# One and a half projection chunks a step, x1's transposes two steps behind, and exponentials ahead of the evictions, in a gated cross-attention block

## The chip, the core and the metric

The kernel runs on one core of a Trainium2 chip. The metric is the device time of one execution in microseconds; the figure for a kernel is the median of its runs. The engines are TensorE (PE; its weight loads are PEld), VectorE (DVE), ScalarE (ACT), GpSimd (POOL) and SyncE (SP, which here only issues DMAs). Each engine runs its own instructions in the order in which they were written; semaphores order them against each other.

## The reference, cut to what matters

x has 32 batches of 128 tokens by 256 features, in float32; ctx has the same shape and is both key and value. There are 16 heads of 16 features.

```python
def reference(x, ctx, g_xattn, g_ffn, wq, bq, wk, bk, wv, bv, wo, bo, wf):
    q = layernorm(x) @ wq.T + bq          # [32, 128, 256], 16 heads of 16
    k = ctx @ wk.T + bk
    v = ctx @ wv.T + bv
    # the arrays' leading axes are (batch, head)
    a = softmax(q @ k.T / sqrt(16)) @ v
    x = x + tanh(g_xattn) * (a @ wo.T + bo)
    s = max(mean(abs(wf)), 1e-5)
    wt = clip(round(wf / s), -1, 1) * s   # ternary weight
    return x + tanh(g_ffn) * (layernorm(x) @ wt.T)
```

In the code, heads are read out of memory in an order that makes the attention of one token a small product over its 16 heads; the projected q, k and v therefore go to DRAM and come back in another order, and so does the attention's output.

## The kernel before

Everything is a software pipeline over the 32 batches (tiles of 128 tokens). Each engine runs `step(s)` for s = 0, 1, 2, ...; in a step, a stage works on tile s minus the stage's entry in `LAG` (line 25): first layer norm 0, `turn` 1, `project` 5, `score` 13, `value` 14, `out` 19, `x1t` and `ffn` 20. There are STEPS = 32 + 20 = 52 steps. The order of work on an engine is that of the code in its `step`.

In a step, TensorE does in this order: `scores` (32 small products for one tile), `values` (32 small products for the tile before, which need its exponentials), `turn` (four transposes of the normalised x and of ctx), `x1t` (two transposes of the second layer norm's output x1n, which must be ready: wait on `x1n_ready`), `out` (four products of the attention output with wo), the first chunk of the projection, `turn_probs` (two transposes of the shifted scores), a second chunk if there is one, and `ffn` (four products).

The projection works on groups of four tiles: six chunks (two each for q, k and v) of six matmuls each, two halves of the contraction (`kc`) by three terms (`PARTS`: the high and low parts of values that were split in two). `CHUNKS` (line 27) says which chunks the four steps of a group do: two, two, one and one. Two PSUM banks take turns (`p_proj[i % 2]`); a chunk waits until the chunk two before it has been kept (`nat_ready`).

ScalarE keeps a chunk (`keep_chunk`, line 423: bank to `nat` with a bias) and issues the DMA that writes it to DRAM. In a step it copies the high part of the turned tile (`xc_hi`), then that of x1's transposes (`x1_hi`), keeps the first chunk, does the two exponentials (line 475) as soon as `turn_probs` is done, and keeps the second chunk.

VectorE in a step: the final addition of the ffn (line 555), the first layer norm's statistics, the row maximum and its subtraction (569, 573), the division of the values (580, 583), a 32x32 block transpose of them into `attn_t` (593), the low part of the turned tile (`xc_lo`, 599), the low part of x1's transposes (`x1_lo`, 604), x1 itself (610) and the second statistics (615, 617). `turn_probs` waits for `x1_lo` of the same step, since both use the bank `p_tx`. GpSimd does the elementwise part of both layer norms (341 to 348) and one addition (354).

SP issues DMAs in its own order (lines 287 to 309). In the step in which a group's four attention outputs are complete (17, 21, 25, ...), it first issues `read_v` (line 260) for a later group, which waits until the last chunk of the group just projected (chunk 5, projected the step before) has been written to DRAM, and then `write_attn` (line 270). In the next step it issues `read_attn` (275), which waits until that write has landed. In the step after that, `out` of the group's first tile waits for what `read_attn` brought (`attn_loaded`). Below, out(0) is `out` of tile 0 in step 19, out(20) that of tile 20 in step 39, out(28) that of tile 28 in step 47.

Of the kernel before, what the change touches and what calls it, by code (L numbers as in the profile page):

```python
# [24 lines left out]
LAG = dict(ln1=0, turn=1, project=5, score=13, value=14, out=19, x1t=20, ffn=20)  # L25

CHUNKS = ((0, 1), (2, 3), (4,), (5,))
# [3 lines left out]
SLOTS = 26  # L31


def gated_block(nc, x, ctx, g_xattn, g_ffn, wq, bq, wk, bk, wv, bv, wo, bo, wf, out, q_dram, k_dram, v_dram,
# [13 lines left out]
    with ExitStack() as es:  # L48
# [150 lines left out]
        def begun(s, stage):  # L199
            return max(0, min(NT, s - LAG[stage] + 1))  # L200

# [184 lines left out]
        def _(act):  # L386
# [54 lines left out]
            def step(s):  # L441
                t = at(s, "turn")
# [13 lines left out]
                o = at(s, "x1t")  # L456
                if o is not None:
                    act.wait_ge(x1_turned, o + 1)
                    if o >= 2:
                        act.wait_ge(ffn_done, o - 1)  # L460
                    act.activation(x1_t[:, o % 2, 0, :], p_x1t, ACT.Copy).then_inc(x1_hi, 1)  # L461
                n = at(s, "project")
                chunks = () if n is None else CHUNKS[n % GROUP]
                for c in chunks[:1]:
                    keep_chunk(n // GROUP, c)
# [12 lines left out]
                for c in chunks[1:]:  # L478
                    keep_chunk(n // GROUP, c)
# [15 lines left out]
        def _(dve):  # L495
# [55 lines left out]
            def step(s):  # L551
# [25 lines left out]
                if v is not None:  # L577
# [7 lines left out]
                                      ALU.mult).then_inc(attn_kept, 1)  # L585
                    g = v // GROUP
# [14 lines left out]
                o = at(s, "x1t")  # L601
                if o is not None:
                    dve.wait_ge(x1_hi, o + 1)
                    dve.tensor_tensor(x1_t[:, o % 2, 1, :], p_x1t, x1_t[:, o % 2, 0, :].bitcast(F32),  # L604
                                      ALU.subtract).then_inc(x1_lo, 1)
# [35 lines left out]
        def _(pe):  # L641
# [65 lines left out]
            def project(g, c):  # L707
                i = 6 * g + c
                if g == 0 and c % KC == 0:
                    pe.wait_ge(w_ready, c + KC)  # L710
                if c == 0:
                    pe.wait_ge(xc_lo, GROUP * (g + 1))
                if i >= 2:
                    pe.wait_ge(nat_ready, i - 1)
                w, src = ((wq_t, 0), (wk_t, KC), (wv_t, KC))[c // KC]
                o = c % KC * P
                for kc in range(KC):
                    for ws, ms in PARTS:
                        last = pe.matmul(p_proj[i % 2][:, :], w[:, ws, kc, o:o + P], xc_t[:, g % 2, ms, src + kc, :],  # L719
                                         start=(kc == 0 and (ws, ms) == PARTS[0]),  # L720
                                         stop=(kc == KC - 1 and (ws, ms) == PARTS[-1]))
                last.then_inc(projected, 1)

            def step(s):
# [4 lines left out]
                if v is not None:  # L729
                    values(v)  # L730
                t = at(s, "turn")
# [13 lines left out]
                o = at(s, "x1t")  # L745
                if o is not None:
                    pe.wait_ge(x1n_ready, o + 1)
                    if o >= 1:
                        pe.wait_ge(x1_lo, o)
                    if begun(s - 1, "score") > 0:  # L750
                        pe.wait_ge(exp_done, 2 * begun(s - 1, "score"))
                    for kc in range(KC):
                        last = pe.transpose(p_x1t[:, kc * L:(kc + 1) * L], x1n[:, o % 2, kc * P:kc * P + P], ident[:, :])  # L753
                    last.then_inc(x1_turned, 1)
# [13 lines left out]
                for c in chunks[:1]:  # L768
                    project(n // GROUP, c)
                if e is not None:  # L770
                    turn_probs(s, e)
                for c in chunks[1:]:
                    project(n // GROUP, c)
# [56 lines left out]
```

## Time and profile before

| | us |
|---|---|
| median of 3 runs | 282.56 |
| lowest, highest | 280.95, 282.57 |
| the profiled execution, its own time | 280.6 |
| its span (first to last instruction) | 278.9 |
| PE busy | 231.7 (83% of the span) |
| DVE busy | 178.2 (64%) |
| POOL busy | 134.0 (48%) |
| ACT busy | 97.3 (35%) |

The rows that follow later come from one profiled execution. Times are microseconds from the span's start. "Idle before" is how long the engine had stood still before an instruction, with the instruction or DMA that ended the wait. Start to start, two rows of a timeline give the time that a piece of work took up on its engine, since matmuls are pipelined and overlap.

### The profile page before, as it was taken

The numbers are of one execution on the slowest core, as the hardware profiler recorded it, in microseconds if no ns is written. First come the engines' busy times: TensorE is split into PE (matmuls) and PEld (weight loads), VectorE is DVE, ScalarE is ACT, GpSimd is POOL, SyncE is SP. The second block draws the span as 40 slices with busy tenths as digits, with TensorE's granted clock in tenths as the row PEclk, the third lists the DMA queues.
The fourth block names the chain that finished last, engine by engine and source line by source line (L and its number), as shares of the span: only waits on it lengthen the run. The fifth ranks groups of instructions, "written<-read, shape, count | busy, mean of one in ns | idle before, by whom it ended". The sixth has DMA issues, their size and how long they took to land. (4 is left out here: it accounts for less than half of the span.)

```text
span 278.9 us, 7564 instructions
## 1 busy us (share of the span) xinstructions
PE 231.7 (83%) x2870; PEld 187.9 (67%) x2870; DVE 178.2 (64%) x448; ACT 97.3 (35%) x186; POOL 134.0 (48%) x302
## 2 busy tenths in 40 slices
PE   1597876998897999999999999999886998764652
PEld 1385764886776788778877887788765776643441
DVE  4567586565565866886688667556675778753341
ACT  4355346444442444434433443333321212210100
POOL 7654737423524565565555553433433363534521
PEclk9999599999999999999999999999999799996675
DMA  7569679897697978788977966694965024151001
GB/s 250 128 229 246 183 190 291 230 260 187 178 259 216 217 227 218 194 198 229 242 186 153 259 151 169 158 258 99 210 155 169 21 101 109 40 167 34 28 19 38
DMA packets 89060, 48.09 MB, mean 172 GB/s; under 512 B 71232, under 2 KB 84928, under 8 KB 89024
## 3 DMA queue, kind: packets, MB, share of 16 engines
q1 hardware_dynamic: 38272, 34.23, 43.6%
q10 hardware_dynamic: 50752, 13.37, 21.4%
q8 instruction: 23, 0.38, 0.6%
q14 instruction: 13, 0.11, 0.1%
HBM read 26.61 MB, written 20.97 MB: 171 GB/s over the span
## 5 line engine op out<-in xcount | busy, mean ns | idle before, releaser
L341 POOL TENSOR_SCALAR ln_c<-mv 128x1 f32<-128x1 f32 x64 | 14.5, 226 | 120.1 <-DVE mv L617 85.0
L438 ACT ACTIVATE nat<-p_proj,bias_col 128x512 f32<-128x512 f32 x48 | 33.6, 700 | 44.2 <-PE p_proj L719 44.0
L699 PE MATMUL p_value<-v_z,probs_t 128*32 128x68 f32 x1024 | 36.4, 294 | 6.2 <-ACT probs_t L475 6.2
L343 POOL TENSOR_TENSOR ln_c<-ln_c,neg_half 128x1 f32<-128x1 f32 x64 | 36.4, 568 | 5.3
L763 PE MATMUL p_out<-wo_t,attn_in 128*128 128x256 f32 x128 | 35.4, 402 | 3.2 <-DMA attn_in<-scratch_attn 3.2
L667 PE MATMUL p_score<-k_z,q_z 128*32 128x64 f32 x1024 | 37.0, 297 | 0.0
L475 ACT ACTIVATE probs_t<-p_tx,half_bias 128x256 f32<-128x256 f32 x64 | 26.9, 472 | 26.2 <-PE p_tx L682 13.9
L699 PEld LDWEIGHTS p_value<-v_z,probs_t 128*32 128x32 f32 x1024 | 29.4, 125 | 9.6 <-ACT probs_t L475 9.6
L449 ACT ACTIVATE xc_t<-p_tr 128x512 fp32r<-128x512 f32 x30 | 17.9, 597 | 44.7 <-PE p_tr L743 43.3
L667 PEld LDWEIGHTS p_score<-k_z,q_z 128*32 128x32 f32 x1024 | 28.5, 143 | 5.6 <-issue 2.5
L461 ACT ACTIVATE x_t<-p_tx 128x256 fp32r<-128x256 f32 x32 | 12.2, 382 | 53.3 <-PE p_tx L753 53.3
L555 DVE SCALAR_TENSOR_TENSOR x_all<-p_ffn,scal,x_all 128x256 f32<-128x256 f32 x32 | 15.4, 482 | 20.8 <-PE p_ffn L781 20.2
L719 PE MATMUL p_proj<-xc_t,wv_t 128*128 128x512 f32 x96 | 28.5, 434 | 0.0
L599 DVE TENSOR_TENSOR xc_t<-p_tr,xc_t 128x512 fp32r<-128x512 f32 x30 | 20.3, 677 | 11.0 <-ACT xc_t L449 11.0
L781 PE MATMUL p_ffn<-wf_t,x_t 128*128 128x256 f32 x128 | 26.2, 333 | 1.2 <-DVE x_t L604 0.9
L569 DVE TENSOR_REDUCE row_max<-p_score 128x16 f32<-128x256 f32 x32 | 13.6, 425 | 21.2 <-PE p_score L667 20.3
L763 PEld LDWEIGHTS p_out<-wo_t,attn_in 128*128 128x128 f32 x128 | 23.0, 201 | 5.7 <-DMA attn_in<-scratch_attn 3.7
L719 PE MATMUL p_proj<-xc_t,wq_t 128*128 128x512 f32 x96 | 26.1, 412 | 0.0
L719 PE MATMUL p_proj<-xc_t,wk_t 128*128 128x512 f32 x96 | 25.9, 410 | 0.0
L753 PE MATMUL p_tx<-ident,x1n 128*128 128x128 f32 x64 | 14.1, 303 | 13.8 <-POOL x1n L348 13.6
L743 PE MATMUL p_tr<-ident,xn 128*128 128x128 f32 x60 | 14.3, 323 | 12.6 <-POOL xn L348 12.6
L781 PEld LDWEIGHTS p_ffn<-wf_t,x_t 128*128 128x128 f32 x128 | 21.0, 219 | 4.2 <-DVE x_t L604 3.2
(83 smaller groups left out, 358.7 us busy)
## 6 DMA issues: line engine op xcount, KB each, us to landing
x_all<-in_x SPq DMA_DIRECT2D x32, 128.0 KB, 3.2
scratch_q<-nat ACTq DMA_DIRECT2D x16, 256.0 KB, 4.0
scratch_k<-nat ACTq DMA_DIRECT2D x16, 256.0 KB, 3.4
q_z<-scratch_q SPq DMA_DIRECT2D x16, 256.0 KB, 4.1
scratch_v<-nat ACTq DMA_DIRECT2D x16, 256.0 KB, 3.5
k_z<-scratch_k SPq DMA_DIRECT2D x64, 64.0 KB, 3.2
v_z<-scratch_v SPq DMA_DIRECT2D x32, 128.0 KB, 2.7
scratch_attn<-attn_t SPq DMA_DIRECT2D x8, 512.0 KB, 3.4
```

What stands on the lines that cost most here:

```text
L341: nc.gpsimd.tensor_scalar(c[:, 0:1], mv[:, slot, 1:2], LN_EPS, None, ALU.add).then_inc(chain, 1)
L343: nc.gpsimd.tensor_tensor(c[:, 1:2], c[:, 0:1], neg_half[:, :], ALU.pow).then_inc(chain, 1)
L438: act.activation(to, src, ACT.Identity, bias=bias_col[:, c:c + 1]).then_inc(nat_ready, 1)
L449: act.activation(xc_t[:, g % 2, 0, :, o:o + L], tr_bank(t)[:, :].rearrange("p (b l) -> p b l", b=2 * KC), ACT.Copy).then_inc(xc_hi, 1)
L475: act.activation(probs_t[:, e % 2, :, half, :], p_turn.rearrange("p (k i) -> p k i", i=HEADS), ACT.Exp, bias=half_bias[:, half:half + 1]). ...
L555: dve.scalar_tensor_tensor(out=x_all[:, f % SLOTS, :], in0=p_ffn[:, 0:D], scalar=scal[:, 4:5], in1=x_all[:, f % SLOTS, :], op0=ALU.mult, o ...
L599: dve.tensor_tensor(xc_t[:, g % 2, 1, :, o:o + L], tr_bank(t)[:, :].rearrange("p (b l) -> p b l", b=2 * KC), xc_t[:, g % 2, 0, :, o:o + L] ...
L667: last = pe.matmul(cols[32 * sq:32 * sq + 32, s2, sl, :, :], q_z[:, g % 2, :, :, :].rearrange("p a i r -> p (a i) r")[:, :, r], k_z[:, g % ...
L699: last = pe.matmul(cells[32 * sq:32 * sq + 32, s2, a, :, :], probs_t[:, v % 2, 8 * s2 + 2 * sq + a, :, :].rearrange("p x i -> p (x i)"), v ...
L719: last = pe.matmul(p_proj[i % 2][:, :], w[:, ws, kc, o:o + P], xc_t[:, g % 2, ms, src + kc, :], start=(kc == 0 and (ws, ms) == PARTS[0]), ...
L763: last = pe.matmul(p_out[:, 0:D], attn_in[:, g % 2, kc, q * P:q * P + P], wo_t[:, kc * D:(kc + 1) * D], start=(kc == 0), stop=(kc == KC - 1))
L781: last = pe.matmul(p_ffn[:, 0:D], x1_t[:, f % 2, part, kc * L:(kc + 1) * L], wf_t[:, kc * D:(kc + 1) * D], start=(kc + part == 0), stop=(k ...
```

## The change

`CHUNKS` now names pieces (chunk, first half, end half). The four steps of a group do: chunk 0 and half of 1; the rest of 1 and chunk 2; chunk 3 and half of 4; the rest of 4 and chunk 5. The first piece stands before `turn_probs`, the second after it, as before. A chunk that is complete is kept by ScalarE in the step that completes it, after the exponentials. `x1t` and `ffn` move from 20 to 21 steps behind, so there is one step more (53), and x_all has 27 slots instead of 26. On TensorE `x1t` now stands ahead of `turn`; on ScalarE `x1_hi` stands first in the step; on VectorE `x1_lo` stands ahead of the block transpose (593).

```diff
@@ -22,13 +22,14 @@
-LAG = dict(ln1=0, turn=1, project=5, score=13, value=14, out=19, x1t=20, ffn=20)
-
-CHUNKS = ((0, 1), (2, 3), (4,), (5,))
+LAG = dict(ln1=0, turn=1, project=5, score=13, value=14, out=19, x1t=21, ffn=21)
+
+
+CHUNKS = (((0, 0, 2), (1, 0, 1)), ((1, 1, 2), (2, 0, 2)), ((3, 0, 2), (4, 0, 1)), ((4, 1, 2), (5, 0, 2)))
-SLOTS = 26
+SLOTS = 27
...
@@ -439,6 +440,12 @@
             def step(s):
+                o = at(s, "x1t")
+                if o is not None:
+                    act.wait_ge(x1_turned, o + 1)
+                    if o >= 2:
+                        act.wait_ge(ffn_done, o - 1)
+                    act.activation(x1_t[:, o % 2, 0, :], p_x1t, ACT.Copy).then_inc(x1_hi, 1)
                 t = at(s, "turn")
                 if t is not None:
...
@@ -453,16 +460,8 @@
-                o = at(s, "x1t")
-                if o is not None:
-                    act.wait_ge(x1_turned, o + 1)
-                    if o >= 2:
-                        act.wait_ge(ffn_done, o - 1)
-                    act.activation(x1_t[:, o % 2, 0, :], p_x1t, ACT.Copy).then_inc(x1_hi, 1)
                 n = at(s, "project")
-                chunks = () if n is None else CHUNKS[n % GROUP]
-                for c in chunks[:1]:
-                    keep_chunk(n // GROUP, c)
+                chunks = () if n is None else [c for c, _, end in CHUNKS[n % GROUP] if end == KC]
...
-                for c in chunks[1:]:
+                for c in chunks:
                     keep_chunk(n // GROUP, c)
...
@@ -583,6 +582,12 @@
                     dve.tensor_tensor(attn[:, :].rearrange("p (k d) -> p k d", d=HD), out3[:, :, 0:HD],
                                       recip[:, :].rearrange("p (k a) -> p k a", a=1).to_broadcast([P, 16, HD]),
                                       ALU.mult).then_inc(attn_kept, 1)
+                o = at(s, "x1t")
+                if o is not None:
+                    dve.wait_ge(x1_hi, o + 1)
+                    dve.tensor_tensor(x1_t[:, o % 2, 1, :], p_x1t, x1_t[:, o % 2, 0, :].bitcast(F32),
+                                      ALU.subtract).then_inc(x1_lo, 1)
+                if v is not None:
...
@@ -598,11 +603,6 @@
-                o = at(s, "x1t")
-                if o is not None:
-                    dve.wait_ge(x1_hi, o + 1)
-                    dve.tensor_tensor(x1_t[:, o % 2, 1, :], p_x1t, x1_t[:, o % 2, 0, :].bitcast(F32),
-                                      ALU.subtract).then_inc(x1_lo, 1)
...
@@ -704,22 +704,23 @@
-            def project(g, c):
+            def project(g, c, first=0, end=KC):
...
-                if i >= 2:
+                if i >= 2 and first == 0:
                     pe.wait_ge(nat_ready, i - 1)
...
-                for kc in range(KC):
+                for kc in range(first, end):
...
-                last.then_inc(projected, 1)
+                if end == KC:
+                    last.then_inc(projected, 1)
...
@@ -728,6 +729,16 @@
                 if v is not None:
                     values(v)
+                o = at(s, "x1t")
+                if o is not None:
+                    pe.wait_ge(x1n_ready, o + 1)
+                    if o >= 1:
+                        pe.wait_ge(x1_lo, o)
+                    if begun(s - 1, "score") > 0:
+                        pe.wait_ge(exp_done, 2 * begun(s - 1, "score"))
+                    for kc in range(KC):
+                        last = pe.transpose(p_x1t[:, kc * L:(kc + 1) * L], x1n[:, o % 2, kc * P:kc * P + P], ident[:, :])
+                    last.then_inc(x1_turned, 1)
                 t = at(s, "turn")
                 if t is not None:
...
@@ -742,16 +753,6 @@
-                o = at(s, "x1t")
-                if o is not None:
-                    pe.wait_ge(x1n_ready, o + 1)
-                    if o >= 1:
-                        pe.wait_ge(x1_lo, o)
-                    if begun(s - 1, "score") > 0:
-                        pe.wait_ge(exp_done, 2 * begun(s - 1, "score"))
-                    for kc in range(KC):
-                        last = pe.transpose(p_x1t[:, kc * L:(kc + 1) * L], x1n[:, o % 2, kc * P:kc * P + P], ident[:, :])
-                    last.then_inc(x1_turned, 1)
...
@@ -765,12 +766,12 @@
                 n = at(s, "project")
                 chunks = () if n is None else CHUNKS[n % GROUP]
-                for c in chunks[:1]:
-                    project(n // GROUP, c)
+                for c, first, end in chunks[:1]:
+                    project(n // GROUP, c, first, end)
                 if e is not None:
                     turn_probs(s, e)
-                for c in chunks[1:]:
-                    project(n // GROUP, c)
+                for c, first, end in chunks[1:]:
+                    project(n // GROUP, c, first, end)
```

## Rows read from the trace of the kernel before

**Rows 1.** Windows: us, PE, PEld, DVE, ACT, POOL busy (xcount), PEclk, DMA share, GB/s

```profile
48.69:200.15 151.46, 145.04 (x2024) 120.54 (x2023) 102.27 (x263) 60.97 (x120) 72.14 (x165) 1.00 0.80 205
200.15:242.21 42.06, 35.09 (x610) 27.90 (x609) 31.59 (x81) 10.77 (x27) 18.38 (x41) 0.96 0.39 103
242.21:278.90 36.69, 19.16 (x98) 13.99 (x98) 13.89 (x36) 2.69 (x7) 14.44 (x32) 0.69 0.18 58
```

**Rows 2.** Waits of PE over the span: us in total, times, longest us

```profile
PE p_tx L753 <- POOL x1n L348: 13.6, 7, 2.4
...
PE p_value L699 <- ACT probs_t L475: 6.2, 13, 0.9
PE p_tx L682 <- DVE x_t L604: 3.7, 7, 0.6
PE p_out L763 <- DMA attn_in<-scratch_attn: 3.2, 2, 2.2
```

**Rows 3.** Timeline of PE, steps 26 to 29: start, us, instruction [idle before <-releaser]

```profile
128.65 1.16 PE L667 MATMUL p_score<-k_z,q_z 128*32 128x64 f32 x32
...
135.82 1.16 PE L667 MATMUL p_score<-k_z,q_z 128*32 128x64 f32 x32
...
141.60 1.15 PE L667 MATMUL p_score<-k_z,q_z 128*32 128x64 f32 x32
143.11 1.13 PE L699 MATMUL p_value<-v_z,probs_t 128*32 128x68 f32 x32 [0.35 <-ACT probs_t L475]
...
147.92 1.15 PE L667 MATMUL p_score<-k_z,q_z 128*32 128x64 f32 x32
```

**Rows 4.** Timeline of PE: scores of steps 17 and 19, and out(0)

```profile
68.46 1.16 PE L667 MATMUL p_score<-k_z,q_z 128*32 128x64 f32 x32
...
80.73 1.15 PE L667 MATMUL p_score<-k_z,q_z 128*32 128x64 f32 x32
...
84.44 1.13 PE L763 MATMUL p_out<-wo_t,attn_in 128*128 128x256 f32 x4 [1.02 <-DMA attn_in<-scratch_attn]
```

**Rows 5.** Timeline of ACT, step 16: chunk 5 kept, its DMA issued, the two exponentials

```profile
68.35 0.71 ACT L438 ACTIVATE nat<-p_proj,bias_col 128x512 f32<-128x512 f32 x1 [0.79 <-PE p_proj L719]
69.09 0.38 ACTq L420 DMA_DIRECT2D scratch_v<-nat  x1
69.57 0.84 ACT L475 ACTIVATE probs_t<-p_tx,half_bias 128x256 f32<-128x256 f32 x2 [0.51 <-ACT nat L438]
```

**Rows 6.** Timeline of SP: read_v, write_attn and read_attn for out(0), read_attn for out(20)

```profile
73.47 1.72 SPq L267 DMA_DIRECT2D v_z<-scratch_v  x4
75.23 0.42 SPq L272 DMA_DIRECT2D scratch_attn<-attn_t  x1
79.38 1.65 SPq L280 DMA_DIRECT2D attn_in<-scratch_attn  x2
...
210.78 1.25 SPq L280 DMA_DIRECT2D attn_in<-scratch_attn  x2
```

**Rows 7.** Timelines of PE (out(20)) and of DVE (step 39)

```profile
215.03 1.64 PE L763 MATMUL p_out<-wo_t,attn_in 128*128 128x256 f32 x4 [2.22 <-DMA attn_in<-scratch_attn]
...
213.14 0.62 DVE L593 STREAM_TRANSPOSE attn_t<-attn 128x256 f32<-128x256 f32 x1
213.61 0.40 DVE L604 TENSOR_TENSOR x_t<-p_tx,x_t 128x256 fp32r<-128x256 f32 x1
```

**Rows 8.** Timeline of PE, the last steps

```profile
263.10 0.69 PE L753 MATMUL p_tx<-ident,x1n 128*128 128x128 f32 x2 [1.96 <-POOL x1n L348]
...
264.94 1.42 PE L781 MATMUL p_ffn<-wf_t,x_t 128*128 128x256 f32 x4
268.74 0.44 PE L753 MATMUL p_tx<-ident,x1n 128*128 128x128 f32 x2 [2.39 <-POOL x1n L348]
...
270.12 1.22 PE L781 MATMUL p_ffn<-wf_t,x_t 128*128 128x256 f32 x4
273.29 0.69 PE L753 MATMUL p_tx<-ident,x1n 128*128 128x128 f32 x2 [1.95 <-POOL x1n L348]
```

## The prediction

> **What bounds the kernel now.** I read the windows of the profile first, by stage, then TensorE's waits, then the timelines of PE, DVE, ACT and SP where those waits stand. The startup ends at 48.69 us, where the first scores start. From there to the last projection (steps 13 to 36) the kernel takes 151.5 us with PE busy for 145.0 of them; the steps without a projection (37 to 44) take 42.1 us with 35.1 busy; the last seven steps (45 to 51) take 36.7 us with 19.2 busy, at a granted clock of 0.69 [rows 1]. So the long stage is bound by PE itself, the last one is not, and the question is which of PE's waits fall in each.
>
> PE waits 13.6 us for x1n, all in the last stage; 6.2 us for exponentials, in 13 places; 3.7 us for x1_lo, seven times in the steps without a projection; and 3.2 us for attention outputs that come back from DRAM, twice [rows 2]. The steady steps show what an exponential costs. Step 26 (two chunks) takes 7.17 us and step 27 (one chunk) 5.78; step 28, also one chunk, takes 6.32, for its values wait 0.35 us for probs_t, and the stop costs about 0.19 more than the idle time, since matmuls no longer overlap [rows 3]. Every step that follows a one-chunk step has that wait; those that follow a two-chunk step have none. The reason is on ACT: a chunk is kept (0.71 us) and its DMA issued (0.38 us) ahead of the two exponentials (0.84 us) [rows 5], and a one-chunk step has only ffn and scores on PE to cover this.
>
> **The pieces, and exponentials first: 7.5 us.** A chunk is worth 7.17 - 5.78 = 1.39 us of PE, half of one 0.70 [rows 3]. The same matmuls are issued, so four steps keep their sum; every step becomes about 6.48 us. After the change, from `turn_probs` to the next values PE has at least half a chunk (0.70) and the scores (143.11 - 141.60 = 1.51 start to start, 0.97 without the wait and what it costs [rows 3]), and in most steps ffn as well; ACT has only the exponentials, 0.84 us [rows 5]. So the wait goes. Of the 13, the last two (steps 37 and 45) lie outside this stage; at about 0.4 each that leaves 6.2 - 0.8 = 5.4 us idle, plus 11 x 0.19 = 2.1: 7.5 us. If something else were late here (DVE is busy 102 of 151 us [rows 1], and `turn_probs` comes 0.70 us earlier in half of the steps), nothing of this would be gained. I take the whole, since x1_lo, which `turn_probs` also waits for, is moved ahead of the block transpose and its input is a step older.
>
> **What is late next: the attention's way through DRAM.** Chunk 5 used to be projected first in its step and kept before the exponentials; now it is projected after `turn_probs` and kept behind the exponentials and chunk 4. Its DMA was issued at 69.09, 0.63 us after the scores of step 17 [rows 4, 5]. Now, counted from `turn_probs`, ACT does the exponentials, keeps chunk 4, issues its DMA and keeps chunk 5, 0.84 + 0.71 + 0.38 + 0.71 = 2.64 us, while PE needs 1.39 us for chunk 5 before the next scores: the issue comes 1.25 us after those scores, about 1.5 with the gaps between the instructions, so 0.6 to 0.9 us later than before; I take 0.9. Behind this write stand, on SP, read_v, which waits for it, then `write_attn`, then `read_attn` and everything SP issues after that. For out(0): read_v at 73.47, the write at 75.23, the read at 79.38, the landing about 84.40 [rows 4, 6]: 15.9 us after the scores of step 17, and 16.8 with the 0.9. PE will be ready earlier: steps 17 and 18 took 80.73 - 68.46 = 12.27 us [rows 4]; without a wait of 0.9 [rows 2] and its 0.2, and without two half chunks, 9.8; without its wait out starts 84.44 - 1.02 - 80.73 = 2.7 us into its step: 12.5. So out(0) waits 4.3 us instead of 1.0: a cost of 3.3. For the next four groups PE needs 2 x 6.48 + 2.7 = 15.7 us. Their way takes 14 to 17 us by the same sum (the write took 4.15 us to land at out(0), the read 5.0; at out(20) the read took 4.25 [rows 4, 6, 7]). Bounds for the four together: nothing, and 6 us (1.5 each); I take 1.2, since later loads of x and ctx end and the way becomes shorter.
>
> The row shows SP issuing `write_attn` the moment read_v is out, though it has nothing to do with v [rows 6]. The Trainium skill, "DMA: Bandwidth & Descriptors", section "Anatomy of one DMA", says that a semaphore wait happens on the issuing sequencer before dispatch; this is the rule that speaks against the change, and the row agrees. The page's fit there (given for the other issuing path), 2.0 us + bytes/436e3, gives an estimate of 3.2 us for the 512 KB write and 2.6 for each 256 KB read; by it out(0) would wait some 3.4 us less, the middle groups not at all, and the sum would come to about 263. The rows' landings are longer, and I go by them.
>
> The new places of x1t on PE and of x1_hi on ACT cost nothing: they stay in their step, and what they push back, turn and its low part, is wanted a step later at the earliest; without that cover it would be the 0.40 us of x1_lo [rows 7] in a step. POOL's second normalisation now waits for an x1t of its own step, but PE does that one ahead of the out on which POOL depends anyway. The 27th slot of x_all takes no time. One x1t (0.44 [rows 8]) and one ffn leave this stage for the step added at the end; I count 0.5. **Steps 13 to 36: -7.5 + 3.3 + 1.2 - 0.5 = -3.5 us.**
>
> **Steps 37 to 44: -1.5 us.** `turn_probs` waits for x1_lo, which stands behind the block transpose: 213.14 to 213.61, 0.47 us [rows 7]. With x1_lo first, the loop x1_lo, turn_probs, ffn, scores, maximum, division, x1_lo is 0.47 shorter in each step. But out(20), in step 39, waits for its read already (2.22 us [rows 7]), so what steps 37 and 38 save is swallowed, and the way starts 0.9 us later for the same reason. That leaves five steps: -2.35 + 0.9.
>
> **Steps 45 to 52: -8.8 us.** Now x1t of a tile follows its out by one step, so out, x1, statistics, POOL's normalisation and x1t run in a line: 4.55 us (268.74 to 273.29) or 5.64 (263.10 to 268.74) a step [rows 8]. Two steps behind, two tiles share that line: 2.3 to 2.8 us a step, if no engine needs more. PE's own work in a step is 270.12 + 1.22 - 268.74 = 2.6 us where half of it still had the higher clock, 264.94 + 1.42 - 263.10 = 3.3 where it was slow throughout [rows 8]. There is one step more: seven steps lie between the x1t of step 45 and the last x1t; at 2.6 each, 18.2. Besides, out(28) in step 47 waits for its attention output, which leaves DVE some 3 us into the stage (values 1.13 [rows 3], division, x1_lo, transpose); a write of 4.15 and a read of 4.25 [rows 6, 7] put it at 11.4, where PE comes at 1.1 + 2 x 2.6 + 0.3 = 6.6. With the DMA queues nearly idle here (share 0.18 [rows 1]) I take 3 us of wait instead of 4.8. With 1.1 ahead of the first x1t and 278.9 - 273.29 = 5.6 behind the last [rows 1, 8] the stage takes 1.1 + 18.2 + 3 + 5.6 = 27.9 instead of 36.7. Bounds: 24 (2.3 a step, 1 us of wait) and 33 (3.3 a step, 3 us), so -13 to -4.
>
> **Startup: nothing, bounds -0.7 and +0.7.** Half a chunk is moved from the steps that come before VectorE's setup work to those after it; either it fills a wait or it comes at the end, right before the first scores (0.70 [rows 3]).
>
> **Sum.** -3.5 - 1.5 - 8.8 = -13.8: a span of 265.1 and, with the 1.7 us around the span, 266.8 us against the profiled execution's 280.6. The median of the runs shown is 2.0 us above that execution; taken from it the sum gives 268.8. Two of the three runs lie at 282.6 and one at 281.0, beside the profiled one; I name 267.5, between the two.
>
> **Rivals.** (1) The way through DRAM is no slower than today, because the writes of q, k and v are spread out more evenly: out(0) and out(20) wait no longer than now. That gives back 3.3 + 1.2 in the long stage and 0.9 + 0.9 (the second is what steps 37 and 38 save) after it: 261. For it: the same bytes in all. Against it: chunk 5's new place on PE and on ACT. Chance 0.16, from 255 to 263.5. (2) The way binds in every group: at a DMA share of 0.80 [rows 1] the write and the read each land 1 us later. Each of the four middle groups then waits up to 2 us more, out(0) and out(20) too: 12 us at most, half of it the likeliest: 273.5. For it: the landings of 4.15 and 5.0 at out(0) [rows 4, 6]. Against it: two groups have 1 to 2 us to spare by my sum. Chance 0.17, from 271 to 281. (3) The wait for exponentials is replaced by one for DVE (the shifted scores or x1_lo, wanted 0.70 us earlier in half of the steps), and the long stage loses its gain: 267.5 + 7.5 = 275. Against it: DVE has a third of that stage idle [rows 1]. Chance 0.05. (4) Slower: the same way through DRAM, at `read_attn` behind `write_attn` behind read_v. It decides once each of six groups takes 13.8 / 6 = 2.3 us more than I count, which is about 18 us after the scores in the middle groups; at 19 us the kernel ends near 287. For it: SP also holds back loads and stores behind these waits. Against it: the longest way seen is 15.9 us. Chance 0.05, from 279.7. The forecast itself, 263.5 to 271: 0.57.
>
> Measurement of this kernel can tell about 1% (279.7 to 285.4 is no change). Faster by more: all of the forecast, (1) and (3) and all but 0.02 of (2): 0.93. Within: that 0.02 and 0.02 of (4): 0.04. Slower: 0.03. The range that should hold the time 8 times in 10 takes the forecast, half of (1) and the nearer two thirds of (2) and (3): 261 to 275.
>
> **What would show it.** In the profile after: no wait of L699 for probs_t in steps 14 to 36, and steady steps of equal length near 6.5 us; out(0) with an idle time of about 4.3 us and out(20) with about 4.5, both released by a DMA; scores of step 21 only some 0.5 us earlier after the first scores than before; no wait of L682 for x1_lo; x1t in the last steps some 2.6 us apart, and one wait of some 3 us at out(28). The prediction is wrong if the middle groups' outs wait too, if out(0) doesn't, or if the last steps stay near 4.5 us because POOL or the lower clock binds them.

## The result, and the profile after

The changed kernel takes 274.26 us (median of 4 runs, 271.28 to 275.92) where the kernel before, run beside it, takes 282.56 (4 runs, 280.95 to 283.58): a ratio of 0.968, with a 95% interval of 0.958 to 0.977. Here and below, medians and ranges are of all runs, and ratios leave out runs more than 1.5% above the fastest of the same kernel. The kernel is faster, and the time lies inside the range of 261 to 275, 0.7 us from its end and 6.8 us above the 267.5 that was named. The profiled execution took 271.28 us, with a span of 269.5.

The windows of the profile after, cut at the same events as [rows 1] (first scores, scores of step 37, values of step 45), with the same columns:

```profile
0.00:48.17 48.17, 30.98 (x142) 24.12 (x142) 30.77 (x71) 22.71 (x33) 29.02 (x66) 0.96 0.79 216
48.17:202.25 154.08, 146.85 (x2018) 123.39 (x2017) 101.24 (x260) 61.03 (x120) 72.53 (x166) 0.97 0.77 200
202.25:242.45 40.20, 34.95 (x610) 28.39 (x609) 30.35 (x81) 10.54 (x25) 17.52 (x38) 0.92 0.41 114
242.45:269.50 27.05, 17.09 (x104) 12.53 (x104) 14.15 (x38) 3.08 (x8) 14.71 (x33) 0.82 0.26 83
```

| stage | before | after | difference | forecast |
|---|---|---|---|---|
| startup | 48.69 | 48.17 | -0.5 | 0 |
| steps 13 to 36 | 151.46 | 154.08 | **+2.6** | -3.5 |
| steps 37 to 44 | 42.06 | 40.20 | -1.9 | -1.5 |
| steps 45 to 52 | 36.69 | 27.05 | -9.6 | -8.8 |

One stage is out of line: the longest became longer. TensorE was busy for 1.8 us more, at a granted clock that fell from 1.00 to 0.97, and idle for 0.8 us more (154.08 - 146.85 against 151.46 - 145.04). TensorE's waits over the span, against [rows 2]:

```profile
PE p_out L764 <- DMA attn_in<-scratch_attn: 14.0, 4, 4.1
...
PE p_tx L740 <- POOL x1n L349: 1.7, 3, 0.6
PE p_tx L682 <- DVE x_t L588: 1.1, 7, 0.2
...
PE p_value L699 <- ACT probs_t L474: 0.4, 1, 0.4
```

The three waits that the change was to remove fell from 13.6, 6.2 and 3.7 us to 1.7, 0.4 and 1.1; the one that the prediction said would take their place, the attention output out of DRAM, grew from 3.2 us to 14.0. It stands in four places, out(0), out(8), out(20) and out(28), and the timeline of PE shows the two in the long stage, out(0) and out(8):

```profile
83.57 2.08 PE L764 MATMUL p_out<-wo_t,attn_in 128*128 128x256 f32 x4 [4.07 <-DMA attn_in<-scratch_attn]
85.08 3.12 PE L719 MATMUL p_proj<-xc_t,wk_t 128*128 128x512 f32 x6
...
89.53 1.15 PE L667 MATMUL p_score<-k_z,q_z 128*32 128x64 f32 x32
...
140.25 2.05 PE L764 MATMUL p_out<-wo_t,attn_in 128*128 128x256 f32 x4 [3.15 <-DMA attn_in<-scratch_attn]
```

Out(0) itself takes 2.08 us where it took 1.13 [rows 4]. From its start to the scores of step 20 pass 5.96 us. The windows of the same execution say why (columns as in [rows 1]):

```profile
82.00:84.00 2.00, 0.43 (x1) 0.43 (x2) 0.00 (x0) 0.00 (x0) 0.00 (x0) 0.57 1.18 329
84.00:86.00 2.00, 2.00 (x6) 1.54 (x6) 0.32 (x1) 0.00 (x0) 0.00 (x0) 0.50 0.65 209
86.00:88.00 2.00, 2.00 (x6) 1.42 (x5) 1.28 (x5) 0.00 (x0) 0.88 (x3) 0.50 0.00 0
...
140.00:142.00 2.00, 1.75 (x5) 1.47 (x5) 0.00 (x0) 0.00 (x0) 0.00 (x0) 0.58 0.26 87
```

After the idle time the granted clock is 0.50, the lower of its two levels (0.57 and 0.58 in the two windows that hold the start of an out), and half of the matmuls' speed is gone for some 5 us after out(0). Step 27, with out(8), takes 11.51 us where its neighbours take 6.48.

The chain of work that ended last, around these two places (start, length, what), shows the way of the attention:

```profile
68.34 4.09 DMA scratch_v<-nat
...
74.39 5.34 DMA scratch_attn<-attn_t
80.17 3.36 DMA attn_in<-scratch_attn
83.57 2.08 PE p_out L764 x4
...
122.21 4.62 DMA scratch_v<-nat
...
129.71 4.39 DMA scratch_attn<-attn_t
134.54 5.67 DMA attn_in<-scratch_attn
140.25 2.05 PE p_out L764 x4
```

The order is the one foretold: a write of v (chunk 5), read_v behind it, then the attention's write, its read, out. Chunk 5's DMA is issued at 68.34, 1.40 us after the scores of step 17 (66.94); before it was 0.63. SP's timeline at the same two places shows what the attention's write (L273) stands behind:

```profile
72.46 1.89 SPq L268 DMA_DIRECT2D v_z<-scratch_v  x4
74.39 0.42 SPq L273 DMA_DIRECT2D scratch_attn<-attn_t  x1
...
126.85 2.82 SPq L268 DMA_DIRECT2D v_z<-scratch_v  x4
129.71 0.42 SPq L273 DMA_DIRECT2D scratch_attn<-attn_t  x1
```

It stands behind a wait, SP's for chunk 5's write, and behind the issuing of read_v's four loads, 1.89 and 2.82 us. VectorE has `attn_t` complete 3.9 us after the scores of the group's step (3.6 in out(0)'s group), and the write leaves after 6.0 to 8.5. In the four middle groups the issuing is the larger part of this delay, 1.7 to 2.9 of 2.1 to 4.6 us; in out(20)'s group the two parts are equal, and in out(0)'s SP waited only 0.3 us for chunk 5 and was issuing other loads until then. The last stage, by the timeline of PE, against [rows 8]:

```profile
243.51 0.44 PE L740 MATMUL p_tx<-ident,x1n 128*128 128x128 f32 x2
...
251.88 2.08 PE L764 MATMUL p_out<-wo_t,attn_in 128*128 128x256 f32 x4 [3.08 <-DMA attn_in<-scratch_attn]
...
259.96 0.44 PE L740 MATMUL p_tx<-ident,x1n 128*128 128x128 f32 x2 [0.55 <-POOL x1n L349]
...
262.64 0.44 PE L740 MATMUL p_tx<-ident,x1n 128*128 128x128 f32 x2 [0.57 <-POOL x1n L349]
...
264.62 0.44 PE L740 MATMUL p_tx<-ident,x1n 128*128 128x128 f32 x2
```

The x1t are 2.0 to 2.7 us apart at the end, where they were 4.55 and 5.64.

### The profile page after: what moved, and what is told of

Same layout as the page of the kernel before. It is cut to its first block, busy times and chain, and to the rows that moved or that the text cites. A ratio compares the mean times of both kernels' runs of the same rounds, so it can differ in the third digit from the quotient of the medians.

```text
span 269.5 us, 7563 instructions
## 1 busy us (share of the span) xinstructions
PE 229.9 (85%) x2870; PEld 188.4 (70%) x2870; DVE 176.5 (66%) x448; ACT 97.3 (36%) x186; POOL 133.8 (50%) x302
## 4 chain that ended last, share of the span: by engine, by line
PE 57%; DMA 18%; DVE 7%; POOL 5%; ACT 4%; issue 4%; SPq 3%; ACTq 0%; POOLq 0%; DVEq 0%
PE p_proj L719 16%; PE p_score L667 9%; PE p_value L699 8%; PE p_out L764 8%; DMA scratch_attn<-attn_t 6%; DMA attn_in<-scratch_attn 6%; DMA scratch_v<-nat 5%; PE p_ffn L782 4%; PE p_tr L754 4%; PE p_tx L740 3%; PE p_tx L682 3%; SPq L268 2%; DMA x_all<-in_x 2%; POOL ln_c L344 2%; ACT nat L439 1%
## 5 line engine op out<-in xcount | busy, mean ns | idle before, releaser
L764 PE MATMUL p_out<-wo_t,attn_in 128*128 128x256 f32 x128 | 37.9, 423 | 14.0 <-DMA attn_in<-scratch_attn 14.0
L764 PEld LDWEIGHTS p_out<-wo_t,attn_in 128*128 128x128 f32 x128 | 24.3, 211 | 17.4 <-DMA attn_in<-scratch_attn 15.0
L699 PEld LDWEIGHTS p_value<-v_z,probs_t 128*32 128x32 f32 x1024 | 30.9, 127 | 0.6 <-ACT probs_t L474 0.6
L719 PE MATMUL p_proj<-xc_t,wk_t 128*128 128x512 f32 x96 | 29.6, 449 | 0.0
L719 PE MATMUL p_proj<-xc_t,wq_t 128*128 128x512 f32 x96 | 29.0, 430 | 0.0
L568 DVE TENSOR_REDUCE row_max<-p_score 128x16 f32<-128x256 f32 x32 | 13.6, 424 | 21.8 <-PE p_score L667 21.1
L610 DVE SCALAR_TENSOR_TENSOR x_all<-p_out,gates_t,x_all 128x256 f32<-128x256 f32 x32 | 14.3, 447 | 18.0 <-PE p_out L764 18.0
L782 PE MATMUL p_ffn<-wf_t,x_t 128*128 128x256 f32 x128 | 22.9, 303 | 2.4 <-DVE x_t L588 2.3
L754 PE MATMUL p_tr<-ident,xn 128*128 128x128 f32 x60 | 13.1, 302 | 12.9 <-POOL xn L349 12.9
L782 PEld LDWEIGHTS p_ffn<-wf_t,x_t 128*128 128x128 f32 x128 | 19.4, 198 | 6.2 <-DVE x_t L588 4.5
```

Source lines behind the costliest of these rows:

```text
L699: last = pe.matmul(cells[32 * sq:32 * sq + 32, s2, a, :, :], probs_t[:, v % 2, 8 * s2 + 2 * sq + a, :, :].rearrange("p x i -> p (x i)"), v ...
L754: last = pe.transpose(tr_bank(t)[:, i * L:(i + 1) * L], src, ident[:, :])
L764: last = pe.matmul(p_out[:, 0:D], attn_in[:, g % 2, kc, q * P:q * P + P], wo_t[:, kc * D:(kc + 1) * D], start=(kc == 0), stop=(kc == KC - 1))
L782: last = pe.matmul(p_ffn[:, 0:D], x1_t[:, f % 2, part, kc * L:(kc + 1) * L], wf_t[:, kc * D:(kc + 1) * D], start=(kc + part == 0), stop=(k ...
```

## The experiments

Two theories of the lost 6 us in the long stage. A: the attention's way, held up on SP by read_v, decides; without it the change is worth some 10 us more at least. B: something else (the pieces themselves, DMA load in general, DVE) makes the outs late, and SP's order matters little. Of the eleven runs below, the first eight change one thing each, in the kernel before, in the changed kernel or in one of the experiments ahead of it; the last three are repeats. All ratios are to the kernel before on the same chip (its medians there: 283.08 for the first four, 282.47 for the next four, 283.85 for the last three).

**1. SP issues `write_attn` ahead of read_v, in the changed kernel.**

```diff
-                if n >= GROUP and n % GROUP == 0 and n // GROUP <= NG:
-                    read_v(n // GROUP - 1)
                 if 0 <= a < NT and a % GROUP == GROUP - 1:
                     write_attn(a // GROUP)
+                if n >= GROUP and n % GROUP == 0 and n // GROUP <= NG:
+                    read_v(n // GROUP - 1)
```

> The changed kernel with one edit on SP: in its step, write_attn is issued ahead of read_v, so the attention output no longer waits for chunk 5's write to land. Theory A (the SP order: the way of the attention output through DRAM is late because it stands behind read_v's wait): the write of out(0)'s group goes out about 4 us after the scores of step 17 instead of 7.5; out(0) waits 0 to 1.5 us instead of 4.07, out(8) not at all instead of 3.15, out(20) under 1 us instead of 3.73; with the clock kept up after them (some 2 to 2.5 us each) the kernel gains 10 to 16 us on 274.3: 258 to 264. Theory B (the DMA queues: the transfers land late whatever the order): the reads land within 1 us of where they do now; 271 to 274.

Measured: 259.89 us (258.17 to 261.17), ratio 0.921 [0.913, 0.928]. SP's timeline around out(0), and out(0) on PE:

```profile
73.75 0.43 SPq L273 DMA_DIRECT2D scratch_attn<-attn_t  x1
74.90 1.88 SPq L268 DMA_DIRECT2D v_z<-scratch_v  x4
77.16 1.10 SPq L281 DMA_DIRECT2D attn_in<-scratch_attn  x2
```

```profile
83.18 1.13 PE L764 MATMUL p_out<-wo_t,attn_in 128*128 128x256 f32 x4 [1.60 <-DMA attn_in<-scratch_attn]
```

Counted from the scores of the group's step, the write leaves after 4.72 us here (73.75 - 69.03) and after 3.9 in the other five groups; in the changed kernel it was 6.0 to 8.5. The middle outs no longer wait, out(0) waits 1.60 and keeps its clock. Window for window the long stage takes 143.94 us instead of 154.08. Step 19 takes 7.64 instead of 12.72 and step 27 takes 6.47 instead of 11.51: these two make up the whole 10.1. From out(0) to the scores of step 20 it is 3.35 us at the full clock, against 5.96: the clock alone cost 2.6. Theory A holds; B would have left the outs late. The swap takes away both read_v's wait and the issuing of its loads ahead of the write, so it doesn't tell the two apart; by SP's timeline the issuing is the larger in the middle groups.

**2. The same swap in the kernel before.**

> The kernel before with the same edit on SP. Theory A: only its own two waits go (1.02 us at out(0), 2.22 at out(20) with about 1.1 of lower clock): 277 to 279.5 against 282.6, so the edit is worth 3 to 5 us here and several times that in the changed kernel; the pieces made the way late. Theory B: 282 to 283.

Measured: 279.05 us (278.11 to 280.32), ratio 0.989 [0.982, 0.997]; no out waits any more, and the saving, whose interval lies just clear of no change, is about that of the two waits of [rows 2]. By the ratios the same swap is worth 3 us there (0.011 x 283) and 13 in the changed kernel ((0.968 - 0.921) x 283; 11 by the second measurement of the latter, below): the change had used up the slack that hid read_v. Before, TensorE reached the outs of tiles 4, 8 and 12 17.6 us after the scores of the group's step, and in the changed kernel it is ready for them after 15.7, while chunk 5's DMA leaves 0.8 to 1.3 us later.

**3. x1's transposes one step behind again, as before, the rest changed.**

```diff
-LAG = dict(ln1=0, turn=1, project=5, score=13, value=14, out=19, x1t=21, ffn=21)
+LAG = dict(ln1=0, turn=1, project=5, score=13, value=14, out=19, x1t=20, ffn=20)
```

> The changed kernel with x1t and ffn 20 steps behind, as before. Theory A (the gain of the change comes from the last stage, by the second step of distance, and its loss from the way through DRAM): the last stage takes 36 to 37 us again instead of 27.05; the steps without a projection 4.6 to 4.8 instead of 4.31, since x1n is late again; in all 282 to 285, no faster than before. Rival (the gain is that of the exponentials and the pieces): at most 2 us slower than the changed kernel, 274 to 276.

Measured: 283.57 us (280.17 to 287.3), ratio 1.000 [0.995, 1.006]. PE's waits:

```profile
PE p_tx L740 <- POOL x1n L349: 17.8, 14, 2.4
...
PE p_out L764 <- DMA attn_in<-scratch_attn: 7.5, 3, 4.0
```

The last stage is back at 38.9 us. So with SP's order as it is, the lag is all of the change's gain, and the other parts together are worth nothing: what they save they lose at out. Here out(8) does not wait; the one middle out that does is out(12), for 1.19 us.

**4. Whole chunks, exponentials first, x1t two behind.**

```diff
-CHUNKS = (((0, 0, 2), (1, 0, 1)), ((1, 1, 2), (2, 0, 2)), ((3, 0, 2), (4, 0, 1)), ((4, 1, 2), (5, 0, 2)))
+CHUNKS = (((0, 0, 2), (1, 0, 2)), ((2, 0, 2), (3, 0, 2)), ((4, 0, 2),), ((5, 0, 2),))
```

> The changed kernel with whole chunks again (two, two, one, one), all kept after the exponentials. Theory A (exponentials first is enough; the pieces only shorten the two steps in which the attention output is under way): out(0) waits about 3 us instead of 4.07, out(8) under 2; values wait 0 to 0.3 us for exponentials in the three one-chunk steps without ffn; 268 to 273, so no slower than the changed kernel. Rival (it takes the equal steps to cover the exponentials): values wait 0.3 to 0.9 in 12 steps again, 277 to 281.

Measured: 270.7 us (268.87 to 271.44), ratio 0.958 [0.949, 0.967]. The exponentials' wait does not come back either (0.5 us, once), and four steady steps take 7.17 + 7.17 + 5.78 + 5.78 = 25.9 us, as the changed kernel's 4 x 6.475. The pieces even out the steps and save nothing beside the order on ACT, which is enough to remove the wait. The way still binds at both ends:

```profile
87.14 2.07 PE L764 MATMUL p_out<-wo_t,attn_in 128*128 128x256 f32 x4 [4.02 <-DMA attn_in<-scratch_attn]
...
215.94 2.08 PE L764 MATMUL p_out<-wo_t,attn_in 128*128 128x256 f32 x4 [5.61 <-DMA attn_in<-scratch_attn]
```

**5. Experiments 4 and 1 together.**

> The changed kernel with whole chunks (two, two, one, one; all kept after the exponentials) and with write_attn ahead of read_v on SP. Theory (the pieces are worth nothing once the exponentials come first; the two-chunk steps give the attention output 1.4 us more on its way): steady groups of four steps take 25.9 us as with the pieces; out(0) waits under 0.5 us instead of 1.60, out(20) and out(28) as with the write first alone; 256.5 to 260, about 1 us below the kernel with the write first alone (259.9). Rival (the pieces matter for throughput): 2 us or more above it.

Measured: 259.9 us (259.45 to 262.18), ratio 0.924 [0.918, 0.930], the same as experiment 1; the microsecond that whole chunks were expected to gain on it did not show. With SP's order mended the pieces are worth nothing in either direction. These two are the best versions found: 22 to 23 us below the kernel before.

**6. The changed kernel, but a chunk that is complete before `turn_probs` is kept ahead of the exponentials.** Chunk 4 then no longer stands between the exponentials and chunk 5.

```diff
-                chunks = () if n is None else [c for c, _, end in CHUNKS[n % GROUP] if end == KC]
+                pieces = () if n is None else CHUNKS[n % GROUP]
+                for c in [c for c, _, end in pieces[:1] if end == KC]:
+                    keep_chunk(n // GROUP, c)
+                chunks = [c for c, _, end in pieces[1:] if end == KC]
```

> The changed kernel, but a chunk that is complete before turn_probs is kept ahead of the exponentials again. Theory (pieces and exponentials first do the same job twice: half a chunk more on PE after turn_probs is cover enough): values wait for exponentials at most 0.4 us, in a few steps without ffn; the long way of the attention output stays, since chunk 5 still comes last; 272 to 276, like the changed kernel. Rival (the order on ACT is what removes the waits): 0.3 us or more in 12 steps or more, 279 or above.

Measured: 268.94 us (267.49 to 270.33), ratio 0.953 [0.946, 0.960], below what either theory had put. In each step one chunk is now kept ahead of the exponentials, as in the kernel before, and still the old wait did not come back, except for 0.2 us in some early steps: half a chunk more on PE behind `turn_probs` covers it. So the pieces alone nearly remove the wait, as the order alone does in experiment 4; either is enough. The middle outs wait little. In the timeline of PE, out(8) and out(16):

```profile
140.25 1.13 PE L767 MATMUL p_out<-wo_t,attn_in 128*128 128x256 f32 x4 [0.29 <-DMA attn_in<-scratch_attn]
...
191.34 1.13 PE L767 MATMUL p_out<-wo_t,attn_in 128*128 128x256 f32 x4 [0.33 <-DMA attn_in<-scratch_attn]
```

Chunk 5's DMA leaves 0.7 to 1.2 us after the scores instead of 0.9 to 1.4, but these 0.2 to 0.3 us are not the 2.9 us by which out(8)'s wait is shorter: in its group chunk 5's write landed in 3.8 instead of 4.6 us, and SP issued read_v in 1.7 us instead of 2.8. This asked for a third theory, M: the middle groups are marginal. A few tenths at the head of the way, or the luck of one landing, decide whether an out waits, and once it waits 3 us the clock makes it 5.

**7. Experiment 1 with x1_lo behind the block transpose, as before.** The edit moves the five lines of x1_lo in DVE's step back behind `dve.transpose`.

> The kernel with write_attn ahead of read_v, with x1_lo behind the block transpose on VectorE as before. Theory (that place is what the steps without a projection gain from): they take 4.75 us instead of 4.31, turn_probs waits 0.5 to 0.6 us for x1_lo in seven or eight of them; attn_turned comes 0.4 us earlier, so out(0), out(20) and out(28) wait up to 0.4 us less; 261 to 263.5 against 259.9. Rival (the gain there is from x1n, a step older): 4.3 to 4.4 us a step, 259 to 260.5.

Measured: 260.94 us (260.06 to 263.53), ratio 0.926 [0.919, 0.934]. The steps without a projection take 4.76 us instead of 4.31, each with the wait of [rows 2], by the timeline of PE:

```profile
202.82 0.41 PE L682 MATMUL p_tx<-ident,shifted 128*128 128x128 f32 x2 [0.61 <-DVE x_t L597]
```

That stage took 41.48 us against 37.18, so the 0.45 a step is shown in the profile (eight times that is 3.6 us; out(20)'s step lost 0.7 more). The median moved by 1 us only, at the edge of what runs of different chips can tell, and the profiled execution is the slowest of the four.

**8. The kernel before with both chunks kept behind the exponentials, and nothing else.**

```diff
-                for c in chunks[:1]:
-                    keep_chunk(n // GROUP, c)
...
-                for c in chunks[1:]:
+                for c in chunks:
                     keep_chunk(n // GROUP, c)
```

> The kernel before with one edit: both chunks are kept after the exponentials. Theory (this alone removes the waits for exponentials, and its gain is partly lost because the v chunk is then written later and the attention output stands behind it on SP): no wait of values for exponentials over 0.3 us; steady groups 25.9 instead of 26.98 us; out(0) waits 2.5 to 4 us instead of 1.02, out(20) 2.7 to 3.5 instead of 2.22, each with lower clock after it; 277 to 281. Rival (without the pieces the waits stay): 282 to 284.

Measured: 284.98 us (282.07 to 287.24), ratio 1.008 [1.004, 1.012]: no gain, a miss. The exponentials' waits are gone (0.5 us left, once), but the timeline of PE has

```profile
87.53 2.07 PE L761 MATMUL p_out<-wo_t,attn_in 128*128 128x256 f32 x4 [3.85 <-DMA attn_in<-scratch_attn]
...
193.55 1.13 PE L761 MATMUL p_out<-wo_t,attn_in 128*128 128x256 f32 x4 [1.52 <-DMA attn_in<-scratch_attn]
```

Chunk 5's DMA leaves 1.1 to 1.6 us after the scores, before 0.14 to 0.63; step 19 takes 11.53 us instead of 6.37 and the long stage 151.1, as before. The steps show both sides: the eleven that had the old wait are 7.3 us shorter together, and the steps of out(0) and out(16) 5.2 and 1.8 us longer. The expectation named the lower clock behind the waits, but its 277 to 281 had too little for it and no wait at out(16). The startup and the last stage of this execution are another 2.2 and 1.6 us longer than in the profile before, which the edit does not explain; the startup lies between 48.2 and 50.9 us in the executions here.

**9 to 11. The changed kernel, experiment 6 and experiment 4 again, side by side on one chip.** They test theory M against a plain difference between the variants.

> The changed kernel itself, beside the next two on one chip. Theory M (in the changed kernel PE reaches the middle groups' outs within a few tenths of a microsecond of the attention output's landing, so one to three of them wait in a given execution, by how the other transfers fall): 270 to 277, spread over 4 us or more, with a wait of 0.3 us or more at one to three of the outs of tiles 4, 8, 12 and 16. Rival (the 5 us between it and the kernel that keeps a chunk before the exponentials is a difference of chips): within 1.5 us of that one here.

> The kernel that keeps a chunk complete before turn_probs ahead of the exponentials, again. Theory M: chunk 5's DMA is issued 0.2 us earlier than in the changed kernel, so fewer and shorter waits at the middle outs: 267 to 272, 2 to 5 us below the changed kernel on this chip. Rival: the same as the changed kernel.

> The kernel with whole chunks, kept after the exponentials, again. Theory M: the middle outs come 17.1 us after the scores of the step of the write instead of 15.7, so they do not wait; out(0) and out(20) wait 4 to 5.6: 269 to 272, 2 to 5 us below the changed kernel on this chip. Rival: the same as the changed kernel.

Measured: 272.67 us (270.69 to 275.2), ratio 0.960 [0.955, 0.965]; 271.93 (269.31 to 277.05), ratio 0.950 [0.946, 0.955], which rests on three of six runs; 270.11 (268.62 to 271.61), ratio 0.952 [0.948, 0.957]. By the ratios the changed kernel is about 1% above the other two, its interval touching the second's and overlapping the third's; by the medians of all runs it is only 0.7 us above the second. That experiment 6 is the faster of the two is likely (the first time 0.953 against 0.968, on different chips) and not shown. The changed kernel's timeline of PE has other waits than the first time:

```profile
85.28 2.08 PE L764 MATMUL p_out<-wo_t,attn_in 128*128 128x256 f32 x4 [5.51 <-DMA attn_in<-scratch_attn]
112.84 1.13 PE L764 MATMUL p_out<-wo_t,attn_in 128*128 128x256 f32 x4 [0.64 <-DMA attn_in<-scratch_attn]
142.24 2.07 PE L764 MATMUL p_out<-wo_t,attn_in 128*128 128x256 f32 x4 [3.23 <-DMA attn_in<-scratch_attn]
```

Out(8) waits in both executions of it, by 3.15 and 3.23 us; in experiment 6 it waits 0.29 and 0.96, and with whole chunks one execution has a middle wait (1.49 us, out(12)) and the other none. So the middle groups are marginal in all three, as theory M has it, though its forecast of no middle wait with whole chunks failed by out(12). That it is the change's own pieces that push out(8) over is not shown: experiment 3 has the same pieces and no wait there. What the two executions of the changed kernel show of that group are three longer legs. Chunk 5's write landed after 4.6 and 4.8 us, where the other three middle groups have 3.3 to 3.8; SP took 2.8 and 2.9 us to issue read_v, where they have 1.7 to 2.5; and the read landed after 5.7 and 5.8 us instead of 3.4 to 4.2. In the second execution SP was still issuing other transfers when chunk 5's write landed, and did not wait for it at all. Why these legs are longer there the traces do not tell.

## Why the prediction was right, and where it was not

**What bounds the kernel, and what is removed: right.** Exponentials: no wait in steps 14 to 36, steady steps of 6.46 to 6.49 us (forecast 6.48). Experiment 1, where the way is no longer late, gives the term its size: its long stage is 7.5 us below that of before, against -7.5 for the exponentials, -0.5 for the step that leaves and +0.6 for out(0)'s longer idle time. Experiment 8 gives it from the kernel before: 7.3 us in the eleven steps. The prediction built in two cures, half a chunk more of cover and the exponentials first, and counted them as one; experiments 4 and 6 show that either would have done.

**What is late next: the right place, mis-sized by 6 us.** Chunk 5's DMA left 1.40 us after the scores (forecast 1.5), out(0) started 16.63 us after those of step 17 (16.8) with an idle time of 4.07 (4.3). Two terms of the sum were too small:
- out(0)'s wait was priced at its idle time, 3.3 us more than before. The lower clock behind it cost another 2.6 (5.96 - 3.35). The prediction had rows of a low clock in the last stage [rows 1, 8] and used them there only; one of out(20), 1.64 us long instead of 1.13 behind its wait of 2.22 [rows 7], showed it ahead of the last stage too.
- The four middle groups were given 1.2 us together, by a way of 14 to 17 us against 15.7 that PE leaves them. Three kept to it; in group 2 the way took 19.0 (write 4.39, read 5.67 us), out(8) waited 3.15 us, and its step cost 11.51 - 6.47 = 5.04 us, 1.9 of that clock. Miss: 3.8. A group pays only when its way is longer than 15.7 us, so one late group costs more than the mean way of the four suggests, and the bound of 1.5 us a group had left the clock out as well.

Together 6.4 us; the stage missed by 6.1 (-3.5 to +2.6), the rest of it having come 0.3 lower than its terms. Two of the prediction's own signs failed with it: a middle out waited, and the scores of step 21 came 1.9 us later after the first scores than before (47.16 against 45.25), not 0.5 earlier.

**SP's order: right, and the largest lever.** That read_v holds up a write that has nothing to do with it was read from [rows 6]; experiments 1 and 2 show its price, 11 to 13 us after the change and 3 before. The prediction spoke of read_v's wait; the trace after has the issuing of its four loads as the larger part in the middle groups. The Trainium skill, "DMA: Bandwidth & Descriptors", section "Anatomy of one DMA", puts a semaphore wait on the issuing sequencer ahead of the dispatch, and the swap agrees with it. Its fit, given for the other issuing path, makes this write 3.2 us (an estimate). The changed kernel's trace differs, with 5.34 and 4.39 us in the chain; in experiment 1, where the write leaves before read_v's four loads, the read follows it after 3.0 to 3.4 us in five groups of six.

**Steps 37 to 44: right, in part by luck.** -1.9 against -1.5: steps of 4.31 us instead of 4.76 (0.45 each, forecast 0.47; experiment 7), out(20) waiting 3.73 us (4.5). The lower clock was left out here too: out(20)'s step is 5.18 us longer than a plain one, 1.45 more than its wait, where before it was 0.67 more (2.89 against 2.22). The shorter wait made up for that, and step 37 lost a wait for exponentials that was not counted.

**Steps 45 to 52: right.** 27.05 us against 27.9: the last x1t comes 21.1 us after the first (forecast 18.2 + 3), out(28) waits 3.08 (3); behind the last x1t 4.9 instead of 5.6. Experiment 3 shows that this part carries the change.

**The sum and the rivals.** That the range held the time is the width it had for rivals 2 and 3: the forecast's own 263.5 to 271 did not hold it. The profiled execution took 271.3 against the sum's 266.8 in its own time: +6.1 in the long stage, and -0.5, -0.4 and -0.8 in the others. The median of the runs lies another 3 us above that execution. The measured time falls among those of rival 2 (the way binds in every group, 271 to 281), but its mechanism came only in one of the four middle groups; rival 1 fell with the waits of 4.07 and 3.73, rival 3 with TensorE's waits for VectorE at L682, 0.16 us each and none before step 37, and rival 4's 2.3 us more in each group came in one middle group.

## What to carry to other kernels

Where a change uses up slack, look first for a queue on which a transfer that is ready stands behind one that is not, and behind the issuing of others: on this kernel a swap of two transfers on SP was worth 3 us before the change and 11 to 13 after it. Price a wait of TensorE with the work behind it at the lower clock (here 1.9 to 2.7 us on top of 3 to 5.5 us of idle time), and price marginal waits group by group, not by their mean. Where two cures of one wait are built in, take them apart: here either was enough, and with the order on ScalarE right, even steps were worth nothing.

## What the runs showed of the hardware

The clock behind a wait: with 3.15 to 5.51 us of idle time at an out in steps 13 to 36, the granted clock stood at its lower level afterwards and the step lost 1.9 to 2.7 us beyond the idle time (changed kernel, both executions, against the same steps of experiment 1). The Trainium skill, "TensorE: Matmul & The Clock Gate", section "HAM oscillation — how this bites in real kernels", describes waits for DMAs that cost TensorE its clock for the work behind them; the changed kernel's trace agrees, with 0.50 after out(0).

The clock need not fall at once. With whole chunks, the second time, out(0) waited 3.69 us and still took 1.26 us; the windows of that execution have the fall behind it (columns as in [rows 1]):

```profile
84.00:86.00 2.00, 0.06 (x1) 0.06 (x1) 0.00 (x0) 0.00 (x0) 0.00 (x0) 1.00 1.22 322
86.00:88.00 2.00, 2.00 (x7) 1.65 (x8) 0.73 (x2) 0.00 (x0) 0.00 (x0) 0.70 0.77 252
88.00:90.00 2.00, 2.00 (x7) 1.29 (x5) 0.87 (x4) 0.00 (x0) 1.22 (x4) 0.50 0.00 1
```

In the same way out(20) waited 1.67 us in experiment 1 and 2.32 in experiment 3 and took 1.13 us itself, and the granted clock was 0.50 within 2 us of its start. So the length of the out alone does not show that the clock held. Over the whole step it held after 1.60 us at out(0) in experiment 1 and after 2.34 us at out(20) in experiment 5, and it fell after 1.33 us at out(0) in experiment 7 (out 1.97 us long, step 19 at 9.00 us instead of 7.64). The length of a wait alone does not decide it; what else does is not settled here.

SP's own time to issue: read_v's four loads took it 1.7 to 2.9 us in steps 17 to 37 of the changed kernel's two executions, and what stood behind them on its queue left that much later.
